# An expert loop on TensorE: register loads, waits and transposes moved into the tile, and the inner layer handed over in two halves

## The diff under test

The expert numbers live in four registers, one per place in the ring; the number of tile w+1 is loaded in the middle of tile w. The transposes of tile w+1 stand after the 12th up product of tile w, the load after the 32nd, the wait for the first half of the next tile's inner layer after the 44th. The wait for the second half stands after the 24th product of the tile that uses it. `up_done`, `activated`, `hidden_hi` and `hidden_lo` count halves; ScalarE and VectorE work on halves of the inner layer.

```diff
--- before.py
+++ after.py
@@ -737,15 +737,19 @@
                 e = act.value_load(tile_e[0:1, bass.ds(w, 1)], min_val=0, max_val=E - 1)
                 s.activation(bcol, b1_cols[:, e, :], ACT.Copy).then_inc(act_step, 1)
                 held(act, passed, act_step, w + 1)
-                held(act, passed, up_done, w + AHEAD + 1)
-                held(act, passed, hidden_lo, w + 1)
-                for m in range(KH):
-                    ins = s.activation(h_f[a][:, m * P:(m + 1) * P], bank[2 * a + m // 4][:, m % 4 * P:(m % 4 + 1) * P], ACT.Gelu,
-                                       bias=bcol[:, m:m + 1], scale=1.0 / UP)
-                ins.then_inc(activated, 1)
-                held(act, passed, activated, w + AHEAD + 1)
-                held(act, passed, down_done, w + 1)
-                s.activation(h_pair[a][0], h_f[a], ACT.Copy).then_inc(hidden_hi, 1)
+                half = KH // 2
+                for h in range(2):
+                    cols = slice(h * half * P, (h + 1) * half * P)
+                    held(act, passed, up_done, 2 * w + (2 * AHEAD + 1 + h))
+                    held(act, passed, hidden_lo, 2 * w + (1 + h))
+                    for m in range(h * half, (h + 1) * half):
+                        ins = s.activation(h_f[a][:, m * P:(m + 1) * P], bank[2 * a + h][:, m % 4 * P:(m % 4 + 1) * P], ACT.Gelu,
+                                           bias=bcol[:, m:m + 1], scale=1.0 / UP)
+                    ins.then_inc(activated, 1)
+                    if h == 0:
+                        held(act, passed, down_done, w + 1)
+                    held(act, passed, activated, 2 * w + (2 * AHEAD + 1 + h))
+                    s.activation(h_pair[a][0][:, cols], h_f[a][:, cols], ACT.Copy).then_inc(hidden_hi, 1)
 
             for w in range(2):
                 activate(w, w)
@@ -1004,7 +1008,7 @@
                             c = k * H + m * P
                             ins = mm(bank[2 * a + m // 4][:, m % 4 * P:(m % 4 + 1) * P], pairs[:, e, c:c + P, wh],
                                      xeT[a][xh][:, k * P:(k + 1) * P], start=(n == 1), stop=(n == K * len(PARTS)))
-                            if m == KH - 1 and n == K * len(PARTS):
+                            if m % (KH // 2) == KH // 2 - 1 and n == K * len(PARTS):
                                 ins.then_inc(up_done, 1)
                             yield
 
@@ -1021,35 +1025,42 @@
                             ins.then_inc(down_done, 1)
                         yield
 
-            def expert_of(w):
-                return pe.value_load(tile_e[0:1, bass.ds(w, 1)], min_val=0, max_val=E - 1)
-
-            def experts_of(w, n):
-
-                return nc.values_load_multi_w_load_instructions(tile_e[0:1, bass.ds(w, n)], engines=[mybir.EngineType.PE],
-                                                                min_val=0, max_val=E - 1, skip_runtime_bounds_check_because="a sum of seven comparisons lies in 0 to 7")[1]
-
-            def hold_down(w):
-                held(pe, passed, hidden_lo, w + AHEAD + 1)
-                held(pe, passed, y_ready, w + 1)
-
-            def hold_all(w):
-
-
-                held(pe, passed, hidden_lo, w + 1)
-
-            def up_and_down(w, a, e_down, e_up):
-
+            expert_reg = [pe.alloc_register(f"expert{r}") for r in range(RING)]
+
+            def load_expert(w, r):
+                pe.reg_load(expert_reg[r], tile_e[0:1, bass.ds(w, 1)])
+
+            def expert_of(r):
+                return pe.snap(expert_reg[r], min_val=0, max_val=E - 1)
+
+            def first_half(w):
+
+                held(pe, passed, hidden_lo, 2 * w + 1)
+
+            def second_half(w):
+
+                held(pe, passed, hidden_lo, 2 * w + 2)
+
+            def alone(steps):
+                for _ in steps:
+                    pass
+
+            def up_and_down(w, a, r, turn, transposes, loads, holds):
+
+                e_up, e_down = expert_of(r), expert_of((r - AHEAD) % RING)
                 down = down_steps(w - AHEAD, a, e_down)
                 for n, _ in enumerate(up_steps(w, a, e_up)):
                     if n % 2:
                         next(down)
-                for _ in down:
-                    pass
-
-            def alone(steps):
-                for _ in steps:
-                    pass
+                    if n == 11 and transposes:
+                        transpose_rows(turn, (r + 1) % RING)
+                    if n == 23:
+                        second_half(w)
+                    if n == 31 and loads:
+                        load_expert(w + 1, (r + 1) % RING)
+                    if n == 43 and holds:
+                        first_half(w + 1)
+                alone(down)
 
             pe.wait_ge(split_even, PAIRS)
             pe.wait_ge(split_odd, PAIRS)
@@ -1057,22 +1068,20 @@
             for w in range(AHEAD):
                 pe.wait_ge(xeT_ready, w + 1)
                 transpose_rows(0, w + 1)
+                load_expert(w, w)
                 alone(up_steps(w, w, expert_of(w)))
+            load_expert(AHEAD, AHEAD)
+            first_half(AHEAD)
             with pe.Fori(0, (W - 4) // UNROLL) as i:
-                experts = experts_of(UNROLL * i, UNROLL + AHEAD)
                 for u in range(UNROLL):
-                    hold_all(UNROLL * i + (AHEAD + u))
-                    transpose_rows(i + (AHEAD + 1 + u) // RING, (AHEAD + 1 + u) % RING)
-                    up_and_down(UNROLL * i + (AHEAD + u), u % 2, experts[u], experts[u + AHEAD])
-            experts = experts_of(W - 4, 4)
-            for a in range(2):
-                hold_all(W - 2 + a)
-                if a == 0:
-                    transpose_rows((W - 1) // RING, (W - 1) % RING)
-                up_and_down(W - 2 + a, a, experts[a], experts[a + 2])
+                    up_and_down(UNROLL * i + (AHEAD + u), u % 2, (AHEAD + u) % RING, i + (AHEAD + 1 + u) // RING, True, True, True)
             for w in range(W - 2, W):
-                hold_down(w)
-                alone(down_steps(w, w % 2, expert_of(w)))
+                last = w == W - 1
+                up_and_down(w, w % 2, w % RING, (w + 1) // RING, not last, not last, not last)
+            for w in range(W, W + AHEAD):
+                first_half(w)
+                second_half(w)
+                alone(down_steps(w - AHEAD, w % 2, expert_of((w - AHEAD) % RING)))
 
 
         @block.vector
@@ -1555,7 +1564,7 @@
 
                 e = dve.value_load(tile_e[0:1, bass.ds(w, 1)], min_val=0, max_val=E - 1)
                 held(dve, passed, xe_transposed, w + 1)
-                held(dve, passed, up_done, w + 1)
+                held(dve, passed, up_done, 2 * w + 2)
                 v.tensor_copy(gcol[:, 0:K], lg_cols[:, e, :])
                 v.tensor_copy(gcol[:, K:2 * K], lb_cols[:, e, :])
                 next_rows(w + RING, r)
@@ -1568,8 +1577,10 @@
                 v.tensor_tensor(xeT[a][1], xeT_f, xeT[a][0], ALU.subtract).then_inc(xeT_ready, 1)
 
             def low_part(w, a):
-                held(dve, passed, hidden_hi, w + 1)
-                v.tensor_tensor(h_pair[a][1], h_f[a], h_pair[a][0], ALU.subtract).then_inc(hidden_lo, 1)
+                for h in range(2):
+                    cols = slice(h * H // 2, (h + 1) * H // 2)
+                    held(dve, passed, hidden_hi, 2 * w + (1 + h))
+                    v.tensor_tensor(h_pair[a][1][:, cols], h_f[a][:, cols], h_pair[a][0][:, cols], ALU.subtract).then_inc(hidden_lo, 1)
 
             def finish_tile(w, a):
                 held(dve, passed, down_done, w + AHEAD + 1)
@@ -1581,7 +1592,9 @@
                 v.tensor_scalar(ys[a], ys[a], slot_w[:, bass.ds(w, 1)], None, ALU.mult).then_inc(y_ready, 1)
 
 
-            for free in (up_done, activated, hidden_lo, down_done, y_ready):
+            for free in (up_done, activated, hidden_lo):
+                dve.sem_inc(free, 2 * AHEAD)
+            for free in (down_done, y_ready):
                 dve.sem_inc(free, AHEAD)
             expert_input(0, 0, 0)
             expert_input(1, 1, 1)
```

## What the kernel has to compute

```python
xe = xn[None, :, :] * ln_g[:, None, :] + ln_b[:, None, :]
h = gelu(einsum('end,edh->enh', xe, W1) + b1[:, None, :], approximate=False)
y = einsum('enh,ehd->end', h, W2) + b2[:, None, :]
sel = take_along_axis(y_tok, top_idx[:, :, None], axis=1)
out = (weights[:, :, None] * sel).sum(axis=1)
```

## Where the time went without the edit

| | us |
|---|---|
| time, median of 3 | 1294.14 |
| the profiled execution | 1293.47 |
| its span | 1291.6 |
| PE busy in the span | 937.3 (73%) |
| DVE busy | 701.2 (54%) |
| ACT busy | 404.0 (31%) |
| POOL busy | 577.9 (45%) |
| L1005, up products, x2688 | 340.5 |
| L1018, down products, x1344 | 325.6 |

### One profiled run, no edit

One profiled execution on the slowest core, in us unless ns is written; L12 is line 12 of the kernel. 1 busy time (PEld: TensorE's weight loads), 2 busy tenths in 40 slices (PEclk: granted clock), 3 DMA queues, 4 the chain that ended last, 5 costly groups with the idle time before them and its releaser, 6 DMA issues.

```text
span 1291.6 us, 29242 instructions
## 1 busy us (share of the span) xinstructions
PE 937.3 (73%) x7711; PEld 761.1 (59%) x7712; DVE 701.2 (54%) x1714; ACT 404.0 (31%) x1010; POOL 577.9 (45%) x539
## 2 busy tenths in 40 slices
PE   0799347776666988988873591107999999999993
PEld 0588235555444877777762481106777777777782
DVE  5776444333333655555544948885555555555551
ACT  1232330000000322222220360384444444544541
POOL 0000477777777777777772000402333434334321
PEclk9999669888888999989996555557999999999997
DMA  9100523333333333333334940001233323233224
GB/s 233 41 0 0 159 87 104 102 106 102 106 102 102 109 110 114 110 113 111 117 104 155 377 168 0 16 0 39 54 57 61 56 54 57 56 58 61 53 42 124
DMA packets 81912, 116.75 MB, mean 90 GB/s; under 512 B 24134, under 2 KB 64157, under 8 KB 81822
## 3 DMA queue, kind: packets, MB, share of 16 engines
q0 software_dynamic: 30720, 69.24, 21.2%
q1 hardware_dynamic: 50560, 46.74, 11.8%
q10 hardware_dynamic: 606, 0.45, 0.2%
HBM read 99.09 MB, written 20.50 MB: 93 GB/s over the span
## 4 chain that ended last, share of the span: by engine, by line
PE 39%; POOL 27%; issue 16%; DVE 9%; ACT 3%; DMA 2%; SPq 1%; POOLq 1%; DVEq 0%; ACTq 0%
POOL wall L511 27%; PE bank L1005 14%; PE bank L1018 12%; PE bank L803 2%; PE bank L810 2%; PE bank L985 2%; PE bank L972 2%; DVE wall L1248 1%; PE bank L790 1%; ACT wall L653 1%; DMA wall<-h_table,idx_s 1%; PE bank L973 1%; DVE xn L1522 1%; PE bank L964 1%; ACT x2T L651 1%
## 5 line engine op out<-in xcount | busy, mean ns | idle before, releaser
L511 POOL DMA_INDIRECT wall<-h_table,idx_s x416 | 416.7, 1002 | 250.4 <-issue 124.3
L1005 PE MATMUL bank<-acc,wall 128*128 128x128 f16 x2688 | 340.5, 223 | 0.2
L1018 PE MATMUL bank<-wall,acc 128*128 x1344 | 325.6, 278 | 2.7 <-DVE acc L1572 2.1
L877 PE MATMUL bank<-wall 128*128 (+1 forms) x832 | 238.2, 450 | 105.4 <-POOLq L515 85.9
L877 PEld LDWEIGHTS bank<-wall 128*128 128x128 f32 x832 | 185.4, 228 | 153.6 <-issue 109.9
L1005 PEld LDWEIGHTS bank<-acc,wall 128*128 x2688 | 226.4, 98 | 49.6 <-issue 1.3
L555 POOL DMA_INDIRECT y_sum<-acc,dest_i x56 | 89.5, 1598 | 229.0 <-DVE acc L1581 192.3
L743 ACT ACTIVATE acc<-bank,acc 128x128 f32<-128x128 f32 x448 | 121.6, 383 | 184.9 <-PE bank L1005 184.9
L548 POOL DMA_INDIRECT xn<-x_rows,take_i x56 | 69.8, 1247 | 200.7 <-DVE take_i L1541 185.2
L1018 PEld LDWEIGHTS bank<-wall,acc 128*128 128x128 f16 x1344 | 130.5, 97 | 5.8 <-issue 3.2
L1237 DVE COPY idx_s<-wall (+1 forms) x48 | 8.8, 184 | 185.8 <-PE bank L877 185.8
(11 more groups left out here) (310 smaller groups left out, 1278.3 us busy)
## 6 DMA issues: line engine op xcount, KB each, us to landing
wall<-in_L_ffn_W SPq DMA_DIRECT2D x16, 1024.0 KB, 12.8
acc<-in_L_ffn_b SPq DMA_DIRECT2D x56, 128.0 KB, 3.1
wall<-h_table,idx_s POOLq DMA_INDIRECT x416
h_table<-acc SPq DMA_DIRECT2D x5, 640.0 KB, 6.0
y_sum<-xn SPq DMA_DIRECT2D x5, 640.0 KB, 8.5
x_rows<-acc SPq DMA_DIRECT2D x5, 640.0 KB, 4.0
out_x<-y_sum SPq DMA_DIRECT2D x1, 3125.0 KB, 12.4
xtile<-in_x SPq DMA_DIRECT2D x24, 128.0 KB
```

The lines of the kernel that those rows point to most:

```text
L511: g.indirect_dma_start(ring[:, slot * GT + j, :], None, table, bass.IndirectOffsetOnAxis(ap=idx_s[:, slot, j:j + 1].bitcast(U32), axis=0)) ...
L877: ins = mm(bank[0][:, 0:D], hot[h][:, j, :], ring[:, g % SLOTS * GT + (h * half + j), :], start=(h == 0 and j == 0), stop=(h == 1 and j == ...
L1005: ins = mm(bank[2 * a + m // 4][:, m % 4 * P:(m % 4 + 1) * P], pairs[:, e, c:c + P, wh], xeT[a][xh][:, k * P:(k + 1) * P], start=(n == 1), ...
L1018: ins = mm(bank[4 + a][:, 0:D], h_pair[a][xh][:, m * P:(m + 1) * P], pairs[:, e, c:c + D, wh], start=(n == 1), stop=(n == KH * len(PARTS)))
```

## A guess before measuring

The prediction took TensorE to bound the expert loop, busy 46.35 of 50 us. Savings of 6.5 (back edge), 3 (start and tail) and 2 us (other tile boundaries) made 11.5 us, giving 1282 us, range 1269 to 1291.

## Timing with the edit

The kernel now needs 1.9% more time.

The changed kernel takes 1317.37 us (median of 4 runs, 1316.64 to 1321.31) against 1293.31 us for the kernel before: 1.0194 times, 95% interval 1.017 to 1.0219, so 24 us slower. The time was outside the range and on the other side of it.

A forecast was written before the change was run, and what follows sets the result against it.

The forecast's parts named there:

- they move into the middle of a tile, where matmuls already handed over can cover them: Loads and waits leave the expert loop's back edge and are hidden mid-tile, saving 6.5 us, up to 20 us.
- counter-case: Four stops inside each tile cost 0.1 us each uncovered: 22 us against 11.5 saved, about 1304 us; slower 0.09.
- 1.54 us edge: TensorE's wait at each trip's end: about 0.5 us loads and waits, about 1.0 us jump and refetch that probably stays.
- The 2 us put down for the other tile boundaries: Small gaps at the tile boundaries other than the loop's back edge; 2 us more saved.
- some 3 us in start and tail: Halves let activation begin early, so a 2.1 us tail wait and a similar one at the start go.
- off the path, as forecast: In the loop, earlier halves keep VectorE's chain off the path as tiles shorten; it ended 0.66 us before the edge.

## Afterwards

### Why the prediction was wrong

**The main cause.** The change puts more stops (waits and register loads) into TensorE's own instruction stream than it takes out, and most of them are not hidden behind products. A trip of four tiles had one load and eight waits; it now has four loads and twelve waits. With the loads put back to one a trip and the two waits for halves put back to one a tile, everything else of the change left in place, the kernel took 1291.34 us against 1317.37 us for the change and 1292.96 us before. The loads undone alone gave 1304.97 us (12.4 us less), one wait alone 1306.98 us (10.4 us less).

**The step that failed: "they move into the middle of a tile, where matmuls already handed over can cover them".** Hardly anything was covered. A load inside a tile costs 0.48 us, a wait for a half 0.23 to 0.25 us, even when its data had been ready for 4.7 us. Only the wait for the gathered rows, which stands alone right before the transposes, is almost free (0.04 us). An extra wait that was always satisfied made the kernel 11.7 us slower, 0.22 us for each of 54 tiles, and moving one wait for a half right behind the transposes saved nothing (1320.05 us). The prediction had the loss in its counter-case, four stops in a tile at 0.1 us each, 22 us in all. The four measured 1.0 us a tile together (0.04 + 0.23 + 0.48 + 0.25), so 54 us. That the counter-case's 1304 us did not miss by more is in part luck, since what the change saves was too small in it as well.

**Loads were miscounted.** The six register loads at the head of a trip were one instruction that fills six registers. The change makes four instructions of it, one in each tile. What a trip pays for loads is now 4 x 0.48 = 1.9 us; the one at the head cost 0.9 us (with it put back there, the edge went from 0.59 to 1.48 us between starts).

**The edge was split the wrong way round.** The prediction gave about 0.5 us of the 1.54 us edge to loads and wait, and 1.0 us to the jump. In the changed kernel, with neither at the edge, the edge's wait is 0.32 us; with the load back it is 1.16 to 1.21 us, with load and wait back 1.47 us. So the change did free about 1.2 us a trip, more than twice what was forecast. The 0.5 us had been read from the loop's exit, where one such load with its waits shows 0.47 us; why the head pays more is open. The 2 us put down for the other tile boundaries were too small too: the three in a trip had 0.27 us each more than usual, 0.8 us a trip or some 10 us in all, and that went.

**The sum by what was measured.** A trip saves 1.2 us at the edge and 0.8 us at its tile boundaries and pays 4 x 1.0 us for stops in the tiles: 2.0 us more. It went from 27.78 to 29.93 us, so all but 0.15 us of the 2.15 is found. That is 13 x 2.15 = 28 us; the waits at the loop's start and in the tail became about 3 us shorter, which leaves 25, and the kernel lost 24.

**The halves.** They were to spare some 3 us in start and tail, and in the changed kernel those waits did go from 4.5 to 1.3 us. Alone on the kernel before, the halves gave 1292.39 against 1292.89 us, a ratio of 0.9994 (0.998 to 1.0007), which shows no gain. Inside the loop the chain through ScalarE and VectorE was off the path, as forecast, and so making it shorter brings nothing there.

**Why so little is covered** is not shown. The weights and inputs of the products depend on the expert, so TensorE's stream has instructions that work out addresses in registers, about two for every three products. Where up products stand alone, the chain and the busy times of the changed kernel have

```profile
881.11 3.57 PE bank L1009 x48
```

```profile
core 0: us, PE busy (x) PEld busy (x) DVE busy (x) ACT busy (x) POOL busy (x), PEclk, DMA share, GB/s
881.10:884.60 3.50, 3.50 (x49) 2.99 (x46) 3.23 (x9) 3.41 (x11) 0.94 (x1) 1.00 0.17 33
```

48 products in 3.57 us, 74 ns each, at a granted clock of 1.00 (2.4 GHz). One reading is that the address instructions set this pace: an array that waits for its instructions has none in store, and whatever else the stream must do is then seen. The one stop that is almost free is followed by products with fixed addresses, the transposes, which fits. But each product here also has a weight load of its own, and 46 of them are busy for 2.99 of the 3.50 us, 65 ns each; they may set the pace as well, and no run parts the two. The Trainium skill gives TensorE a queue of 64 ("TensorE: Matmul & The Clock Gate", section "Architectural detail: the array is 16× 32×32, not 1× 128×128"). By that figure, as an estimate, a stop of 0.25 us, the time of three products, could be covered; the traces here show that, but for the wait before the transposes, it was not. "Perfetto Trace Analysis" of the Trainium skill, section "Sequencer Loop", says that control instructions are carried out by the engine's sequencer, the same one that hands over the products; that agrees with the gaps.

**What stays open.** Why the load at the trip's head costs about 0.9 us and one in a tile 0.48 us; whether the number of registers, the address worked out from the loop's counter or the jump makes the difference was not tried. Why the wait before the transposes is almost free was not tried either; in the kernel before, two waits in a row stand in front of them at each tile boundary, and together they cost 0.27 us, so what covers one does not cover two. Each of these waits also adds one to a counter, and what the adding costs by itself was not measured.

### What to carry to other kernels

Before a wait or a register load is moved "under" the products of the same engine, measure the price of one stop: add one that is always satisfied to the inner tile and read starts against starts. Do not take it for granted that products already handed over cover it. Here one wait had a price of about 0.22 us, so the number of stops counted more than what they waited for, and one load that fills many registers and one wait for a whole tile beat several small ones. And a finer hand-over pays only where the chain that it shortens ends last, here in start and tail. Compare starts with starts, since busy time and named waits hide gaps of this kind.

### What was not expected of the hardware

- A wait on TensorE against a register's value that is already satisfied cost 0.15 to 0.25 us in the gap where it stands, at four places in a tile, and 0.22 us a tile by the time of the kernel with one added. Alone right before the transposes it cost 0.04 us.
- One register load inside a tile cost 0.48 us of TensorE's time, one that fills six registers at the loop's head 0.9 us; the loop's jump with nothing beside it shows a wait of 0.32 us.
- TensorE's busy time stayed at 46.4 of 50 us, while the products in that stretch fell from 532 to 499.
